# A new order of steps in a software-pipelined transformer stack, and a GAT output from divided exponentials on column halves

## The edit

Three things change. (1) The table of steps: the two MLPs (mid and end) take turns, block by block, in place 4; the linear attention's and the GAT's steps move to other places; the prelude and the first projections of the next sequence stand one head earlier. (2) The GAT's exponentials are divided by their sums on VectorE before they are transposed, each direction has its own buffer for the transposed ones, and the values become the stationary operand: both directions accumulate in PSUM with features on partitions, 64 output features on each half of the array's columns. VectorE adds the bias and the GAT's input there, and four transposes turn the result to tokens. (3) Three buffers for a gated bias row become one, which pays for the new buffer, and a GpSimd addition of the GAT's input goes away. Waits follow the new order. A part that isn't shown moves the GAT's bias to columns in the setup.

```diff
-    (3, "C"): (("mid", "norm_t0"), ("end", "norm_t4"), ("lin", "lin_q"), ("mid", "xr2"), ("end", "xr6")),
-    (4, "A"): (("end", "up3_0"), ("mid", "up0")),
-    (4, "C"): (("end", "up3_1"), ("end", "down3_0"), ("mid", "up1"), ("mid", "down0"), ("end", "down3_1"), ("mid", "down1")),
-    (5, "A"): (("lin", "lin_qexp"),),
-    (6, "A"): (("end", "up3_2"), ("mid", "up2")),
-    (6, "C"): (("end", "up3_3"), ("end", "down3_2"), ("mid", "up3"), ("mid", "down2"), ("end", "down3"), ("mid", "down")),
-    (7, "A"): (("lin", "lin_v"), ("lin", "lin_k_t"), ("lin", "xr4")),
-    (7, "C"): (("mid", "x2_t"),),
-    (8, "A"): (("lin", "lin_q_t"), ("lin", "lin_ctx")),
-    (8, "C"): (("mid", "self_feat"),),
-    (9, "A"): (("lin", "lin_y"),),
-    (9, "C"): (("mid", "self_t"),),
-    (10, "A"): (("mid", "gat_kvw"), ("mid", "gat_k"), ("lin", "z2")),
+    (3, "C"): (("mid", "norm_t0"), ("end", "norm_t4")),
+    (4, "A"): (("mid", "up0"), ("end", "up3_0")),
+    (4, "C"): (("mid", "up1"), ("mid", "down0"), ("end", "up3_1"), ("end", "down3_0"), ("mid", "up2"), ("mid", "down1"),
+               ("end", "up3_2"), ("end", "down3_1"), ("mid", "up3"), ("mid", "down2"), ("end", "up3_3"), ("end", "down3_2"),
+               ("mid", "xr2"), ("end", "xr6"), ("lin", "xr4"), ("mid", "down"), ("end", "down3")),
+    (5, "A"): (("lin", "lin_q"),),
+    (5, "C"): (("mid", "x2_t"),),
+    (6, "A"): (("lin", "lin_qexp"), ("lin", "lin_v")),
+    (6, "C"): (("mid", "self_feat"),),
+    (7, "A"): (("lin", "lin_k_t"), ("lin", "lin_q_t")),
+    (7, "C"): (("mid", "self_t"),),
+    (8, "A"): (("lin", "lin_ctx"),),
+    (8, "C"): (("mid", "gat_k"),),
+    (9, "A"): (("mid", "gat_q0"), ("lin", "lin_y")),
+    (10, "A"): (("mid", "gat_kvw"), ("lin", "z2")),
     (10, "C"): (("lin", "norm_t2"),),
-    (11, "A"): (("mid", "gat_q0"), ("mid", "gat_q1")),
+    (11, "A"): (("mid", "gat_q1"),),
     (11, "C"): (("lin", "lin_out"),),
-    (12, "A"): (("l3", "z3"), ("mid", "gat_s0")),
+    (12, "A"): (("l3", "z3"),),
+    (12, "C"): (("mid", "gat_s0"),),
     (13, "A"): (("l3", "norm_t3"), ("mid", "gat_s1"), ("l3", "xr5")),
-    (13, "C"): (("l3", "q3"), ("l3", "k3")),
+    (13, "C"): (("l3", "q3"), ("l3", "k3"), ("mid", "gat_n0")),
     (14, "A"): (("mid", "gat_e00"), ("mid", "gat_e01")),
-    (14, "C"): (("l3", "v3"), ("l3", "s3")),
-    (15, "A"): (("mid", "gat_o0"), ("mid", "gat_e10")),
+    (14, "C"): (("mid", "gat_exp1"), ("l3", "v3"), ("l3", "s3"), ("mid", "gat_n1")),
+    (15, "A"): (("mid", "gat_e10"), ("mid", "gat_e11")),
     (15, "C"): (("l3", "p3_n"),),
-    (16, "A"): (("mid", "gat_e11"), ("l3", "p3_t")),
-    (17, "A"): (("mid", "gat_o1"),),
+    (16, "A"): (("mid", "gat_o"), ("l3", "p3_t")),
+    (17, "A"): (("mid", "gat_t"),),
...
+        e_back = sb("e_back", [P, TT, 2 * TOK])
...
+                        pe.wait_ge(act_l3, count_at(ACT_L3, "gelu3_3", b - 1))
...
-                def gat_e(d, tt, bank, free):
-                    def run():
-                        pe.wait_ge(act_mid, A(f"gat_exp{d}"))
-                        free()
+                def gat_e(d, tt):
+                    def run():
+                        pe.wait_ge(dve_mid, D(f"gat_n{d}"))
+                        if d == 0:
+                            pe.wait_ge(dve_mid, D("gat_m1"))
+                        else:
+                            pe.wait_ge(act_mid, A(f"gat_ec0{tt}"))
                         for k in range(GROUPS):
-                            last = nc.tensor.transpose(ps_m[0:GAT_ROWS, bank, k * P:(k + 1) * P],
+                            last = nc.tensor.transpose(ps_m[0:GAT_ROWS, tt, k * P:(k + 1) * P],
                                                        e[d][:, tt * 320 + k * GAT_ROWS:tt * 320 + (k + 1) * GAT_ROWS], ident)
                         return last
                     return run
 
-                def gat_o(d):
-                    def run():
-                        pe.wait_ge(act_mid, A(f"gat_ec{d}1"))
-                        for tt in range(TT):
-                            for k in range(GROUPS):
-                                last = mm(mid(d)[:, tt, k * 64:(k + 1) * 64], e_t[0:GAT_ROWS, tt, k * P:(k + 1) * P],
-                                          vbd[0:GAT_ROWS, d, k * 64:(k + 1) * 64], start=True, stop=True)
-                        return last
-                    return run
+                def gat_o():
+                    pe.wait_ge(act_mid, A("gat_ec11"))
+                    for c in range(DC):
+                        for d in range(2):
+                            for h in range(2):
+                                k = 2 * c + h
+                                last = mm(mid(0)[h * 64:(h + 1) * 64, c, :], vbd[0:GAT_ROWS, d, k * 64:(k + 1) * 64],
+                                          e_t[d][0:GAT_ROWS, :, k * P:(k + 1) * P], start=(d == 0), stop=(d == 1))
+                    return last
+
+                def gat_t():
+                    pe.wait_ge(dve_mid, D("gat_acc"))
+                    return turn(mid(1), tile(5))
...
-                            pe.wait_ge(dve_lin, count_at(DVE_LIN, "lin_qb", b + 1))
+                            pe.wait_ge(act_lin, count_at(ACT_LIN, "lin_kexp", b + 1))
...
-                        if hd == 12 and pre:
-                            prelude(i + 1)
-                        if hd in (13, 14) and pre:
-                            proj("qk", hd - 13, i + 1)
-                        if hd == 15 and pre:
+                        if hd in (12, 13) and pre:
+                            proj("qk", hd - 12, i + 1)
+                        if hd == 14 and pre:
                             proj("v", 0, i + 1)
                     run_steps(hd + 1, "C")
+                    if hd == 11 and pre:
+                        prelude(i + 1)
...
-                def gat_e(d):
-                    def run():
+                def gat_n(d):
+                    def run():
+                        e3 = e[d].rearrange("p (r n) -> p r n", n=NONGT)
                         dve.wait_ge(act_mid, A(f"gat_exp{d}"))
-                        V.tensor_reduce(small_mid[:, 1 + d, :], e[d].rearrange("p (r n) -> p r n", n=NONGT), AX.X, ALU.add).then_inc(dve_mid, 1)
+                        V.tensor_reduce(small_mid[:, 1 + d, :], e3, AX.X, ALU.add).then_inc(dve_mid, 1)
                         dve.wait_ge(dve_mid, D(f"gat_den{d}"))
                         V.reciprocal(small_mid[:, 1 + d, :], small_mid[:, 1 + d, :]).then_inc(dve_mid, 1)
-                    return run
-
-                def gat_o(d):
-                    def run():
-                        dve.wait_ge(pe_mid, PE(f"gat_o{d}"))
-                        dve.wait_ge(dve_mid, D("gat_rec1" if d == 0 else "gat_acc0"))
-                        tt_(tile(0).rearrange("p t (h g) -> p (t h) g", g=GAT_D), ps_m[:, d, :].rearrange("p (r g) -> p r g", g=GAT_D),
-                            small_mid[:, 1 + d, :].unsqueeze(2).broadcast_to([P, 2 * GAT_H, GAT_D]), ALU.mult).then_inc(dve_mid, 1)
-                        dve.wait_ge(dve_mid, D(f"gat_n{d}"))
-                        tt_(tile(5), tile(5), tile(0), ALU.add).then_inc(dve_mid, 1)
-                        if d == 1:
-                            dve.wait_ge(dve_mid, D("gat_acc1"))
-                            V.scalar_tensor_tensor(x3[:], tile(5), 0.0, x_mid[:], ALU.max, ALU.add).then_inc(dve_mid, 1)
-                    return run
+                        dve.wait_ge(dve_mid, D(f"gat_rec{d}"))
+                        tt_(e3, e3, small_mid[:, 1 + d, :].unsqueeze(2).broadcast_to([P, 2 * GAT_H, NONGT]), ALU.mult).then_inc(dve_mid, 1)
+                    return run
+
+                def gat_o():
+                    dve.wait_ge(pe_mid, PE("gat_o"))
+                    for c in range(DC):
+                        last = V.scalar_tensor_tensor(tile(5)[:, c, :], mid(0)[:, c, :], gat_cols[:, c:c + 1], tile(2)[:, c, :],
+                                                      ALU.add, ALU.add)
+                    last.then_inc(dve_mid, 1)
+
+                def gat_t():
+                    dve.wait_ge(pe_mid, PE("gat_t"))
+                    V.scalar_tensor_tensor(x3[:], mid(1), 0.0, x_mid[:], ALU.max, ALU.add).then_inc(dve_mid, 1)
...
-                def self_feat():
-                    pool.wait_ge(dve_mid, D("u"))
-                    G.tensor_tensor(tile(5), tile(1), per_tile(gat_row[:]), ALU.add).then_inc(pool_mid, 1)
...
```

More of the change, by code:

```diff
@@ L56 @@
 NPROJ = len(PROJ_USES)
-PE_MID = ("attn_proj", "norm_t0", "up0", "up1", "down0", "down1", "up2", "up3", "down2", "down", "x2_t", "self_feat",
-          "self_t", "gat_kvw", "gat_k", "gat_q0", "gat_q1", "gat_s0", "gat_s1", "gat_e00", "gat_e01", "gat_o0",
-          "gat_e10", "gat_e11", "gat_o1")
+PE_MID = ("attn_proj", "norm_t0", "up0", "up1", "down0", "up2", "down1", "up3", "down2", "down", "x2_t", "self_feat",
+          "self_t", "gat_k", "gat_q0", "gat_kvw", "gat_q1", "gat_s0", "gat_s1", "gat_e00", "gat_e01", "gat_e10",
+          "gat_e11", "gat_o", "gat_t")
```

(95 more changed lines are left out.)

## The computation

```python
def _gat_attention(self_feat, cond_adj, label_bias, Wq, bq, Wk, bk, Wout, bout):   # H=16, dh=16, NONGT=20
    kv = self_feat[:, :ng]
    qh = (self_feat @ Wq.T + bq).reshape(B, N, H, dh)
    kh = (kv @ Wk.T + bk).reshape(B, ng, H, dh)
    aff = jnp.einsum('bnhd,bmhd->bnhm', qh, kh) * (1.0 / np.sqrt(dh))
    aff = jnp.where(mask, aff, NEG) + label_bias[:, :, None, :]
    w = jax.nn.softmax(aff, axis=-1)
    out_t = jnp.einsum('bnhm,bmf->bnhf', w, kv)
    out = jnp.einsum('bnhf,hgf->bnhg', out_t, Wout) + bout.reshape(H, F // H)
...
output = self_feat
for d in range(2):
    output = output + _gat_attention(self_feat, cond, vb, Wq[d], bq[d], Wk[d], bk[d], Wout[d], bout[d])
return exp_v + jax.nn.relu(output)
```

## Where the time went without the edit

| what | value |
|---|---|
| TensorE (PE) busy | 4014.8 us, 91% |
| VectorE (DVE) busy | 2174.0 us, 49% |
| ScalarE (ACT) busy | 2073.6 us, 47% |
| GpSimd (POOL) busy | 515.3 us, 12% |
| chain that ended last | PE 67%, DVE 19%, ACT 10%, issue 2% |
| mean DMA rate | 16 GB/s |
| one block of 8 matmuls of 256 columns (a projection, an MLP quarter), from its start to the next block's | 1.7 us |
| the four-transposes step from its start to the next block's | 0.4 us |

### Its profile

One profiled execution on the slowest core, in us unless ns is written; L12 is line 12 of the kernel. 1 busy time (PEld: TensorE's weight loads), 2 busy tenths in 40 slices (PEclk: granted clock), 3 DMA queues, 4 the chain that ended last, 5 costly groups with the idle time before them and its releaser, 6 DMA issues.

```text
span 4401.4 us, 58576 instructions
## 1 busy us (share of the span) xinstructions
PE 4014.8 (91%) x22492; PEld 3280.5 (75%) x22492; DVE 2174.0 (49%) x5419; ACT 2073.6 (47%) x5259; POOL 515.3 (12%) x805
## 2 busy tenths in 40 slices
PE   6889999999999999999999999999999999999986
PEld 5677777777777777777777777777777777777775
DVE  3454455454455454455444454544554544554542
ACT  3544444544444544444544444444445444445432
POOL 0011111011111011110111110111110111110111
PEclk9999999999999999999999999999999999999998
DMA  4000000000000000000000000000000000000000
GB/s 175 6 12 13 15 12 14 11 8 13 15 12 12 7 14 13 14 12 12 7 14 13 12 15 11 8 14 14 12 15 8 11 13 14 12 12 7 12 11 5
DMA packets 33428, 69.55 MB, mean 16 GB/s; under 512 B 4192, under 2 KB 12384, under 8 KB 32384
## 3 DMA queue, kind: packets, MB, share of 16 engines
q1 hardware_dynamic: 33152, 65.81, 4.7%
HBM read 57.31 MB, written 8.49 MB: 15 GB/s over the span
## 4 chain that ended last, share of the span: by engine, by line
PE 67%; DVE 19%; ACT 10%; issue 2%; POOL 1%; DMA 0%; SPq 0%; DVEq 0%; POOLq 0%
PE ps_b L423 7%; PE ps_m L415 6%; PE ps_b L415 5%; PE ps_m L423 5%; PE ps_m L432 5%; PE ps_b L432 5%; PE ps_s L468 5%; PE ps_t L488 4%; PE ps_p L454 4%; PE ps_p L415 4%; ACT probs L801 4%; PE ps_t L407 4%; DVE probs L1090 3%; PE ps_m L581 3%; DVE neg_max L1082 2%
## 5 line engine op out<-in xcount | busy, mean ns | idle before, releaser
L801 ACT ACTIVATE probs<-ps_s,neg_max 128x256 f32<-128x256 f32 x1024 | 477.2, 473 | 410.7 <-DVE neg_max L1082 409.7
L1082 DVE TENSOR_REDUCE neg_max<-ps_s 128x2 f32<-128x512 f32 x512 | 350.2, 684 | 392.0 <-PE ps_s L468 392.0
L454 PE MATMUL ps_p<-ha,w_wqkv 128*128 128x256 f32 x2048 | 492.7, 384 | 4.6 <-ACT ha L785 2.3
L807 ACT ACTIVATE probs_t<-ps_t 128x512 f32<-128x512 f32 x512 | 306.0, 598 | 366.4 <-PE ps_t L407 366.4
L454 PEld LDWEIGHTS ps_p<-ha,w_wqkv 128*128 128x128 f32 x2048 | 380.3, 192 | 52.5 <-ACT ha L785 2.9
L1090 DVE TENSOR_SCALAR probs<-probs,row_rec 128x256 f32<-128x256 f32 x1024 | 395.2, 428 | 18.2
L407 PE MATMUL ps_t<-masks,probs 128*128 128x128 f32 x2048 | 321.5, 280 | 32.1 <-issue 25.5
L813 ACT ACTIVATE o_t<-ps_t 128x256 f32<-128x256 f32 x256 | 97.9, 383 | 512.3 <-PE ps_t L488 512.3
L468 PE MATMUL ps_s<-qk 64*128 64x256 f32 x2048 | 291.3, 403 | 47.9 <-ACT qk L796 46.2
L407 PEld LDWEIGHTS ps_t<-masks,probs 128*128 128x128 f32 x2048 | 230.1, 141 | 140.2 <-issue 125.5
L423 PE MATMUL ps_b<-h_l,w_w 128*128 128x256 f32 x1024 | 254.4, 392 | 74.5 <-ACT g_back L950 59.0
(11 more groups left out here) (201 smaller groups left out, 7109.4 us busy)
## 6 DMA issues: line engine op xcount, KB each, us to landing
adj<-in_adj SPq DMA_DIRECT2D x32, 440.0 KB, 4.4
xa<-in_x SPq DMA_DIRECT2D x32, 256.0 KB, 2.6
mod_rows<-mod_rows_scratch SPq DMA_DIRECT2D x32, 256.0 KB, 3.6
out<-tmp_l SPq DMA_DIRECT2D x32, 256.0 KB, 2.0
w_w<-in_w SPq DMA_DIRECT2D x4, 1024.0 KB, 10.9
g_msa<-mod_rows_scratch SPq DMA_DIRECT2D x32, 128.0 KB, 2.9
cond_row<-in_cond SPq DMA_DIRECT2D x32, 128.0 KB, 3.1
tmp<-in_w_mod SPq DMA_DIRECT2D x13, 256.0 KB, 2.7
```

The lines of the kernel that those rows point to most:

```text
L454: last = mm(bank_p[:, c, :], w["wqkv"][:, kk, c * INNER + k * P:c * INNER + k * P + P], ha[:, kk, :], start=(kk == 0), stop=(kk == 1))
L801: last = go(probs[:, hd % 2, tt, :], ps_s[:, hd % 2, tt * TOK:(tt + 1) * TOK], ACT.Exp, bias=neg_max[:, hd % 4, tt:tt + 1], accum_out=row_ ...
L807: go(probs_t[:, hd % 2], ps_t[:].rearrange("p (a b) -> p a b", a=2), ACT.Copy).then_inc(probs_copied, 1)
L1082: V.tensor_reduce(neg_max[:, hd % 4, :], ps_s[:, hd % 2, :].rearrange("p (a b) -> p a b", a=2), AX.X, ALU.max, negate=True).then_inc(max_r ...
```

## Timing with the edit

The edit saved 4.7% of the run time.

The kernel after takes 4194.19 us (median of 4 runs, 4188.86 to 4196.93) against 4399.86 us before (4 runs); the ratio is 0.9531, 95% interval 0.9515 to 0.9548. That is 206 us less. The profiled execution took 4194.25 us, with a span of 4192.1 us.

A forecast was written before the change was run, and what follows sets the result against it. TensorE, busy 91% of the span, was taken as the bound. Savings of 2.2 + 1.9 + 1.2 + 0.8 + 1.7 less 2.0 gave 5.8 us a sequence, 180 us over some 31, 190 with smaller waits: 4212 us, range 4140 to 4300.

The forecast's parts named there:

- GAT product and its transposes: GAT output: 32 short matmuls of 3.9 us become eight of 1.1 us plus transposes of 0.6; about 2.2 us a sequence saved.
- wait for g_back: TensorE's 1.9 us wait a sequence goes, as alternating the MLPs puts two other blocks of 1.7 us behind each GELU.
- wait for kv_rep: TensorE's 1.2 us wait a sequence goes, because gat_kvw moves two places from self_c.
- wait ahead of lin_q: TensorE's 0.8 us wait a sequence for tmp_lin was to go with the new order.
- waits for h_l ahead of q3: Of TensorE's 2.8 us wait a sequence, a projection moved in ahead of q3 fills 1.7 us; the rest stays.
- wait ahead of norm_t2: Between lin_y and norm_t2 TensorE loses gat_k, self_t and the kv_rep wait as filler; 1.2 us a sequence given back.
- wait ahead of the GAT's output transposes, and the divided exponentials: Final transposes wait for two VectorE passes, 0.5 us a sequence; divided exponentials may add 0.3.
- two smaller waits: Smaller waits of TensorE were to raise the total saving from 180 to 190 us.
- this crowding: With 14 MLP blocks in one place, heads crowd the rest: 8 us a sequence lost, about 4470 us; slower given 0.05.

## Afterwards

### Why the prediction was right

The forecast was 4212 us (4140 to 4300) for a kernel that took 4402.46; measured were 4194.19 against 4399.86, ratio 0.9531 (0.9515 to 0.9548).

**The main cause is that TensorE, the engine that bounds the kernel, waits less in the new order of steps: it is idle for 277 us in place of 387, and the clock no longer falls behind its longest wait, which gave another 42 us in the two products q3 and k3 alone.** The new form of the GAT product is the smaller part. With the whole GAT part alone in the old order the kernel took 4384.7 us against 4400.3, 16 us less, and TensorE was idle for 399 us. With the new order, the exponentials divided early, and the product in its old form in two halves, it took 4250.0, 150 us less than before. The new form is worth 56 us on top of that, of which some 20 are the clock, by an estimate: with the old form the clock still fell behind a wait of 2.4 us in 12 of 20 sequences, and the same matmuls of the heads took 25 us more. The new order with the GAT wholly as before was not run.

The terms of the forecast against the two traces, over all sequences:

| term | forecast, us a sequence | measured, us in the whole trace |
|---|---|---|
| GAT product and its transposes | -2.2 | 3.6 to 1.9 + 0.44 us a sequence, x32 = -40 |
| wait for g_back (GELU of the last layer's MLP) | -1.9 | 59.0 to 1.9 = -57 |
| wait for kv_rep (an input of the GAT's values) | -1.2 | 38.1 to under 1 = -38 |
| wait ahead of lin_q (a projection of the linear attention), and its return ahead of up0, the first MLP block (wait for h_mid) | -0.8 | -23 and +51 = +28 |
| waits for h_l ahead of q3 and for qk, the heads' projections | -1.7 | 85.4 + 46.2 to 6.5 + 6.1 + 70.8 = -48 |
| clock behind the h_l wait (q3 and k3) | none | 105.5 + 65.2 to 67.3 + 61.7 = -42 |
| wait ahead of norm_t2 (transposes of the linear attention's second norm) | +1.2 | 14.4 to 40.5 = +26 |
| wait ahead of the GAT's output transposes, and the divided exponentials | +0.8 | +13 and +8 |
| two smaller waits (issue, VectorE's lin_q) | -0.3 | 25.5 + 14.5 to 2.2 + 1.1 = -37 |

The rows add up to 187 of the 209 us between the two traces; the rest is spread over smaller groups.

- *The new product takes 1.1 us and saves 2.2 with its transposes.* Mis-sized. A float32 matmul of the program stands in the trace as two records (four matmuls added for each sequence show as eight); the forecast took the time of eight records of the attention's weighing for the eight matmuls of the new product, which are 16 records. They took 1.9 us. The saving is 1.3 us.
- *Two blocks of the other MLP behind each GELU take the g_back wait away.* The wait went, but not by that alone: it stood behind table loads of 1.283 us between Exp and Gelu, which the forecast did not name, and the 134 loads became 68. The blocks and the loads changed together and are not separated. And the alternating MLPs alone, in the old order, did not change the time (4402.4 against 4397.0, ratio 1.0005, 0.9993 to 1.0017). The gain came back as a wait for g_mid, the first MLP's GELU, within the block and as waits for probs_t and qk, a head's transposed softmax and its projections, behind it, where the heads had no other work between them. The forecast named this crowding as the strongest way to fail, at 4470 us. In the kernel after these waits are gone, and lin_q, lin_v and the self-features stand there; that they are what prevents them is read from the trace and was not run by itself.
- *A projection moved ahead of q3 fills 1.7 us of the wait.* Right as a sum, 1.6 us a sequence, but not in its place: the 2.8 us for h_l went whole, and the wait for qk, 1.3 us before, is now 2.4 us and stands ahead of the next sequence's prelude. With the prelude put back one head the kernel took 4247.4 us, 53 more: 35 of idle time and 19 of slower matmuls.
- *Left out: the clock.* With only 1.7 us of useless matmuls put into the 2.8 us wait of the kernel before, it took 4360.5 us against 4397.0, 37 us less, and q3 fell from 585 to 393 ns a matmul. The forecast counted a wait as its length; this one cost about half as much again.
- *Left out: where lin_q's wait goes.* It had filled the time until up0 could start. With lin_q gone from place 3 TensorE waits 1.7 us for h_mid each sequence, 51 us in all. This and the product's size took back what the clock and the small waits gave (some 83 us against 70), so that the sum came within 18 us is in part luck.

The Trainium skill (page "TensorE: Matmul & The Clock Gate", section "HAM oscillation — how this bites in real kernels") tells that idle gaps between bursts of matmuls lower TensorE's clock and that the next burst starts slow. The trace of before and the filled wait agree, although the gaps that it tells of are longer than the 2.8 us here. The fall during an unbroken row of short matmuls is not in that rule; it is this case's own, from the run with 32 of them in a row (4291.7 us) and the one with the same 32 in two halves (4250.0).

Not separated are the places of the single steps of the linear attention and the GAT, and what the alternating MLPs are worth within the new order; for both only the whole is measured.

### What to carry to other kernels

Where one engine is over 90% busy, list its waits per pass with what is in flight on the others, and ask of each moved step both what it fills at its new place and what it had filled at the old one. A gap of TensorE that is followed by a lower granted clock costs more than its length: compare the mean time of equal matmuls behind the gap and elsewhere, and put work there, even useless work as a test. Group the functions of ScalarE by table, but give the engines that it serves something to do meanwhile.

### What the runs showed of the hardware

- The granted clock fell to 0.50 behind an idle time of 2.8 us in 19 of 19 sequences of the kernel before, but in 7 of 19 with only the MLPs alternating, in 16 of 19 with the GAT's part alone and in 13 of 20 of the kernel after with the next sequence's prelude put back one head. Behind an idle time of 2.4 us it fell in 15 of 20 and 12 of 20 sequences of the two kernels with the old product in the new order, and in none of 21 of the kernel after. The length of the gap alone does not decide it here.
- It also fell with TensorE busy for 5.3 of the 5.4 us ahead: 3 us into a row of 32 short matmuls (80 rows, 64 columns moved each), in 15 of 20 sequences, and stayed low for 6 us. In two halves of 16 with two transposing steps between, no window of 2 us was under 0.95 in any of 20 sequences.
- Eight float32 matmuls of 256 columns on alternating column halves took 1.9 us, 0.24 each, against 1.7 us for four across the full width, 0.43 each.
- A float32 matmul stands in the trace as two records: four added for each of 32 sequences show as 256.
